# Scoring two units ahead of attending instead of one, with four squares in memory

**Profiler page.** How to read it: one execution, slowest core, us unless ns; L and a number is a source line. 1 busy time by engine, 2 the same in 40 slices (tenths; PEclk the granted TensorE clock), 3 DMA queues, 4 the chain that set the end, 5 groups by cost and what they waited for, 6 DMA issues and landing times.

```text
span 3381.1 us, 40014 instructions
## 1 busy us (share of the span) xinstructions
PE 3016.6 (89%) x12864; PEld 2438.1 (72%) x12864; DVE 2055.0 (61%) x2581; ACT 1490.3 (44%) x2126; POOL 1929.4 (57%) x1130
## 2 busy tenths in 40 slices
PE   6988898898998888988889888998899989899997
PEld 4777677776777767776777767777777777777775
DVE  5665656656566564656656656566565656656563
ACT  4544434445354353444535445353453534534453
POOL 4664656556465474655646556465564655647464
PEclk9999999999999999999999999999999999999999
DMA  7767777676776777767777676776767767677676
GB/s 275 226 187 249 220 218 229 187 250 212 238 221 189 253 207 239 220 187 253 207 240 223 192 243 200 243 229 190 243 206 241 223 192 242 207 251 218 203 215 183
DMA packets 265852, 748.57 MB, mean 221 GB/s; under 512 B 18720, under 2 KB 18720, under 8 KB 257312
## 3 DMA queue, kind: packets, MB, share of 16 engines
q1 hardware_dynamic: 265488, 745.61, 72.2%
q10 hardware_dynamic: 144, 0.01, 0.0%
HBM read 437.27 MB, written 308.28 MB: 221 GB/s over the span
## 4 chain that ended last, share of the span: by engine, by line
PE 38%; DMA 21%; issue 11%; DVE 10%; POOL 10%; ACT 5%; SPq 4%; DVEq 0%; POOLq 0%; ACTq 0%
PE ring L757 17%; DMA squares_dram<-blocks 12%; PE attended L757 11%; PE bank L757 10%; POOL turned L402 7%; DMA turned<-squares_dram 6%; DVE blocks L613 4%; SPq L292 4%; DMA rows<-x_dram 3%; ACT turned_hi L490 3%; DVE neg_max L605 2%; POOL x_in L391 2%; DVE rows L639 1%; ACT probs L484 1%; DVE v_lo L628 1%
## 5 line engine op out<-in xcount | busy, mean ns | idle before, releaser
L402 POOL TENSOR_TENSOR turned<-turned,turned_hi 128x1024 fp32r<-128x1024 f32 x512 | 1239.4, 2452 | 424.0 <-ACT turned_hi L490 423.9
L396 POOL TENSOR_SCALAR probs<-probs,row_scale 128x1024 f32<-128x1024 f32 x512 | 577.0, 1128 | 988.3 <-DVE row_scale L609 983.1
L757 PE MATMUL ring<-y_hi,w_now 128*128 128x512 f32 x3072 | 984.7, 395 | 44.1 <-DVEq L642 27.2
L484 ACT ACTIVATE probs<-bank,neg_max 128x1024 f32<-128x1024 f32 x512 | 572.2, 1118 | 1023.0 <-DVE neg_max L605 1022.7
L605 DVE TENSOR_REDUCE neg_max<-bank 128x1 f32<-128x1024 f32 x512 | 619.4, 1221 | 273.1 <-PE bank L757 252.2
L490 ACT ACTIVATE turned_hi<-turned 128x1024 fp32r<-128x1024 f32 x512 | 518.5, 1052 | 534.4 <-DMA turned<-squares_dram 534.2
L757 PEld LDWEIGHTS ring<-y_hi,w_now 128*128 128x128 f32 x3072 | 584.9, 190 | 174.0 <-issue 49.7
L613 DVE STREAM_TRANSPOSE blocks<-probs 128x1024 f32<-128x1024 f32 x512 | 618.6, 1228 | 38.7 <-DMA squares_dram<-blocks 28.0
L757 PE MATMUL attended<-turned_hi,v_hi 128*128 128x512 f32 x1024 | 437.0, 427 | 217.7 <-POOL turned L402 216.0
L757 PE MATMUL ring<-y_lo,w_now 128*128 128x512 f32 x1536 | 604.5, 394 | 0.0
L757 PE MATMUL bank<-k_hi,q_hi 128*128 128x512 f32 x1024 | 421.3, 411 | 71.2 <-ACT probs L484 66.7
(11 more groups left out here) (57 smaller groups left out, 2770.1 us busy)
## 6 DMA issues: line engine op xcount, KB each, us to landing
squares_dram<-blocks SPq DMA_DIRECT2D x512, 512.0 KB, 8.1
turned<-squares_dram SPq DMA_DIRECT2D x256, 1024.0 KB, 5.6
w_now<-w_split_dram SPq DMA_DIRECT2D x62, 1536.0 KB, 9.5
x_in<-x_dram SPq DMA_DIRECT2D x64, 512.0 KB, 10.7
rows<-x_dram SPq DMA_DIRECT2D x128, 256.0 KB, 5.5
out_dram<-rows SPq DMA_DIRECT2D x128, 256.0 KB, 2.1
w_split_dram<-w_now SPq DMA_DIRECT2D x2, 1536.0 KB, 9.1
blocks<-w_qkv_dram SPq DMA_DIRECT2D x2, 768.0 KB, 8.2
```

What stands on the lines that cost most here:

```text
L396: pool.tensor_scalar(probs[:, t, :], probs[:, t, :], row_scale[:, t:t + 1], 1.0, ALU.mult, ALU.mult).then_inc(probs_ready, 1)
L402: pool.tensor_tensor(turned[:, :, pair, :], turned[:, :, pair, :].bitcast(F32), turned_hi[:, :, pair, :].bitcast(F32), ALU.subtract).then_ ...
L484: act.activation(probs[:, t, :], scores_of(t), ACT.Exp, bias=neg_max[:, t:t + 1], accum_out=row_sum[:, t:t + 1]).then_inc(exp_ready, 1)
L757: done = nc.tensor.matmul(psum, left, right, start=(m == 0), stop=(m == final))
```

**Old kernel.**

- time, median of 3 runs: 3380.39 us (3376.43 to 3386.6)
- profiled execution: time / span: 3382.85 us / 3381.1 us
- mean granted TensorE clock in it, as a share of full speed: 0.953
- TensorE busy, matmuls: 3016.6 us (89%), 12,864
- VectorE, ScalarE, GpSimd busy: 2055.0 (61%), 1490.3 (44%), 1929.4 us (57%)
- DMA queue of SyncE, share of 16 engines: 72.2%, 745.61 MB
- chain that ended last: PE 38%, DMA 21%, issue 11%, DVE 10%, POOL 10%, ACT 5%

**Task.**

```python
mean = jnp.mean(x, axis=(1, 2, 3), keepdims=True)
var = jnp.var(x, axis=(1, 2, 3), keepdims=True)
y = (x - mean) / jnp.sqrt(var + EPS)
y = y * gn_weight[None, :, None, None] + gn_bias[None, :, None, None]
y = y.reshape(b, c, s).transpose(0, 2, 1)
q, k, v = jnp.split(y @ qkv_w.T + qkv_b, 3, axis=-1)     # then split into heads
attn = jnp.einsum('bhqd,bhkd->bhqk', q, k) * scale
attn = jax.nn.softmax(attn, axis=-1)
o = jnp.einsum('bhqk,bhkd->bhqd', attn, v)
o = o.transpose(0, 2, 1, 3).reshape(b, s, c) @ out_w.T + out_b
return x + o.transpose(0, 2, 1).reshape(b, c, h, w)
```

**Modification.** TensorE scores unit s+2 in step s where it scored unit s+1, and begins unit s+3 where it began s+2. For that the squares lie in four slots, so that a unit's write and its read back are a step further apart. SyncE issues in step n first the two reads of unit n and then the write of unit n+2 (before: the write of unit n, then its reads); in step 8 the reload of the residual rows comes ahead of both reads. The projections to k, q and v of a head, the statistics and the normalisation of the next image come one step earlier, the transposition of v (`tv`) stays in its step, and the start computes three units of scores instead of two. Waits that named a unit name the new one.

The diff, cut to its core (prologues of the engines, and the last batch's cases, left out):

```diff
 NEXT = HEADS
+AHEAD = 2
 FIRST_RESULTS = [("mean", 0, 0), ("variance", 0, 0), ("k", 0, 0), ("k", 0, 1), ("q", 0, 0),
-                 ("vt", 0, 0), ("vt", 0, 1), ("q", 0, 1), ("tv", 0, 0), ("tv", 0, 1)]
+                 ("vt", 0, 0), ("vt", 0, 1), ("q", 0, 1), ("k", 1, 0), ("k", 1, 1), ("q", 1, 0),
+                 ("tv", 0, 0), ("tv", 0, 1)]
 
 
 def segment(s, last):
-    h = s // 2
-    if last and s >= 6:
-        return {6: [("tv", 3, 0), ("tv", 3, 1)], 7: [("project", 0, m) for m in range(CC)],
-                8: [("project", 1, m) for m in range(CC)]}[s]
-    keys = [("k", h + 1, 0), ("k", h + 1, 1), ("q", h + 1, 0)]
-    turned = [("tv", h, 0), ("tv", h, 1)]
-    if s == 0:
-        return keys
-    if s == 8:
+
+    turned = [("tv", s // 2, 0), ("tv", s // 2, 1)] if s % 2 == 0 and s > 0 and not (last and s == UNITS) else []
+    if s == UNITS:
         return turned + [("project", 1, m) for m in range(CC)]
-    if s % 2 == 0:
-        return turned + ([("variance", 0, 0)] if s == 4 and not last else []) + keys
-    mean = [("mean", 0, 0)] if s == 3 and not last else []
-    queries = [("vt", h + 1, 0), ("vt", h + 1, 1), ("q", h + 1, 1)]
-    return mean + queries + ([("project", 0, m) for m in range(CC)] if s == 7 else [])
+    h = (s + 3) // 2
+    if last and h >= HEADS:
+        keys = []
+    elif s % 2:
+        keys = [("k", h, 0), ("k", h, 1), ("q", h, 0)]
+    else:
+        keys = [("q", h, 1), ("vt", h, 0), ("vt", h, 1)]
+    before = [("mean", 0, 0)] if s == 3 and not last else []
+    after = [("variance", 0, 0)] if s == 3 and not last else []
+    return turned + before + keys + after + ([("project", 0, m) for m in range(CC)] if s == 7 else [])
 
 
 def in_order(last):
...
             def save_blocks(n):
                 for a in range(GROUPS):
                     sp.dma_start(
-                        squares[n % 2, :, a, :].rearrange("(g j) n -> j g n", g=GROUPS),
+                        squares[n % 4, :, a, :].rearrange("(g j) n -> j g n", g=GROUPS),
                         blocks[a * SQ:(a + 1) * SQ, :, :, :].rearrange("p g c n -> p g (c n)"),
                     ).then_inc(blocks_saved[n % 2], DMA_DONE)
 
@@ -298,7 +299,7 @@
                 tiles = slice(i * TILES, (i + 1) * TILES)
                 sp.dma_start(
                     turned[:, :, tiles, :].rearrange("p a c n -> p a (c n)").bitcast(F32),
-                    squares[n % 2, :, :, i * HALF:(i + 1) * HALF],
+                    squares[n % 4, :, :, i * HALF:(i + 1) * HALF],
                 ).then_inc(turned_landed[i][n % 2], DMA_DONE)
 
...
                     if n == UNITS:
                         for m in range(CC):
                             store(m, 0)
+                        for m in range(CC):
+                            load_rows(m, 0)
                     if n < UNITS or not last:
-                        sp.wait_ge(blocks_ready, TILES * UNITS * b + TILES * (n + 1))
-                        save_blocks(n)
                         sp.wait_ge(blocks_saved[n % 2], saved_by(b, n))
                         sp.sem_inc(sp_turn, 1)
                         sp.wait_ge(attend_done, PAIRS * (UNITS * b + n - 1) + 2)
                         load_turned(0, n)
-                    if n == UNITS:
-                        for m in range(CC):
-                            load_rows(m, 0)
-                    if n < UNITS or not last:
                         sp.wait_ge(attend_done, PAIRS * (UNITS * b + n))
                         load_turned(1, n)
-                    if n == 2:
-                        load_weights(3, place.count(("q", 1, 1)))
-                    if n in (4, 6) and not last:
-                        load_weights(n // 2 + 2, place.count(("q", n // 2, 1)))
+                    if n == 1:
+                        load_weights(3, place.count(("vt", 1, 1)))
+                    if n in (3, 5) and not last:
+                        load_weights((n + 5) // 2, place.count(("vt", (n + 1) // 2, 1)))
+                    if n + AHEAD < UNITS or not last:
+                        sp.wait_ge(blocks_ready, TILES * UNITS * b + TILES * (n + AHEAD + 1))
+                        save_blocks(n + AHEAD)
...
             def batch(b, last):
                 for s in range(1, UNITS + 1):
-                    here, ahead = UNITS * b + s, UNITS * b + s + 1
-                    scored = s < UNITS - 1 or not last
+                    here, ahead = UNITS * b + s, UNITS * b + s + AHEAD
+                    scored = s + AHEAD < UNITS or not last
                     attends = s < UNITS or not last
                     if scored:
                         for t in range(TILES):
@@ -432,16 +433,16 @@
                     if attends:
                         low_part(here, 0)
                         low_part(here, 1)
-                    if s == 5 and not last:
+                    if s == 4 and not last:
                         normalise(2)
                     if attends:
                         low_part(here, 2)
                         low_part(here, 3)
-                    if s == 4 and not last:
+                    if s == 3 and not last:
                         gains(b + 1)
                         normalise(0)
                         normalise(1)
-                    if s == 5 and not last:
+                    if s == 4 and not last:
                         normalise(3)
 
...
                 for s in range(1, UNITS + 1):
-                    ahead = UNITS * b + s + 1
-                    scored = s < UNITS - 1 or not last
+                    ahead = UNITS * b + s + AHEAD
+                    scored = s + AHEAD < UNITS or not last
                     attends = s < UNITS or not last
                     split = [r for r in segment(s, last) if two_parts(r)]
                     if scored:
                         exponential(ahead, 0)
                         exponential(ahead, 1)
                     o_part(b, s - 1)
-                    if s % 2 == 0 and split:
-                        high(place, split.pop(0))
+                    while split and split[0][0] == "tv":
                         high(place, split.pop(0))
                     if scored:
                         exponential(ahead, 2)
@@ -540,18 +539,18 @@
                     if attends:
                         high_part(b, s, 0)
                         high_part(b, s, 1)
-                    if len(split) > 1:
+                    if split:
                         high(place, split.pop(0))
                     if attends:
                         high_part(b, s, 2)
-                    if len(split) > 1:
+                    if split:
                         high(place, split.pop(0))
                     if attends:
                         high_part(b, s, 3)
                     for result in split:
                         high(place, result)
-                    if s == 5 and not last:
-                        act.wait_ge(ring_ready, place.count(("q", 3, 1)))
+                    if s == 4 and not last:
+                        act.wait_ge(ring_ready, place.count(("vt", 3, 1)))
                         for c in range(CC):
                             y_part(b + 1, c)
 
...
                     if results and results[0][0] == "mean":
-                        whole_mean(b + 1, place)
-                        results.pop(0)
-                    if results and results[0][0] == "variance":
-                        whole_variance(b + 1, place)
-                        results.pop(0)
+                        finish_next()
                     if scored:
-                        saved(b, s)
-                        turn(ahead, 0)
-                    if results:
-                        finish(place, results.pop(0), b)
-                    if scored:
-                        turn(ahead, 1)
-                        turn(ahead, 2)
-                    if results:
-                        finish(place, results.pop(0), b)
-                    if scored:
-                        turn(ahead, 3)
-                    for result in results:
-                        finish(place, result, b)
+                        saved(b, s + AHEAD - 1)
+                    for t in range(TILES):
+                        if scored:
+                            turn(ahead, t)
+                        if t < TILES - 1 and results:
+                            finish_next()
+                    while results:
+                        finish_next()
                     if s in (1, 2) and not last:
                         partition_statistics(b + 1, 2 * s - 2)
                         partition_statistics(b + 1, 2 * s - 1)
                     if s == 2 and not last:
                         gather_statistics(b + 1)
-                    if s == 5 and not last:
+                    if s == 4 and not last:
                         for c in range(CC):
                             y_part(b + 1, c)
 
...
                 def fill(result):
                     kind, h, n = result
```

(88 more changed lines are left out.)

**Forecast.** The prediction took TensorE to bound the kernel, its matmuls fitting in at most 2,916 us. Savings of about 185 (attending's wait), 60 (busy time) and 45 us (other idle) made 3,380 - 290 = 3,090 us, range 2,970 to 3,240.

**Effect.** The kernel now needs 4.7% more time.

The changed kernel takes 3539.71 us (median of 3, 3534.67 to 3541.37); its ratio to the kernel before is 1.0466, 95% interval 1.0435 to 1.0496. It is slower, by some 159 us.

A forecast was written before the change was run, and what follows sets the result against it.

The forecast's parts named there:

- 290 us: Whole kernel: total predicted saving, about 185 us of attending's wait, some 60 of busy time and about 45 of other idle.
- TensorE sets the pace: TensorE, whole kernel: 12,864 matmuls fit in at most 2,916 us; the profile shows 3,016.6 us busy and 364 us idle.
- Write and read leave the path: Squares' round trip through memory, about 21 us from last transposition to attending: one more whole unit takes write and read off.
- What stays is the read after the previous attending, hidden by scores and three fills: Path to attending: read, high and low parts remain, some 10 us, with scores and three fills of 2.72 us to hide it.
- Some 185 of 216 us of attending's wait go: TensorE's attending: of its 216.0 us wait for GpSimd's low part, about 185 us would go.
- Some 60 us of busy time go, as the clock rises: TensorE: of the 100 us by which busy time exceeds 2,916, some 60 go, as fewer waits lower the clock.
- About 45 us of other idle go: TensorE: of the other 148 us idle, about 45 go, the reload of the residual rows being earlier.
- The strongest way to be slower: Single block buffer: transpositions, issue, write and two reads loop in 26.9 us a unit, giving 3,440 us; chance of slower 0.06.

**Why the prediction was wrong.**

The forecast was 3,090 us, 8.6% faster; the kernel took 3539.71 us, 4.66% slower.

**The main cause** is a part of the change that the forecast passed over: in every second step it moved q ahead of the two halves of v, and in every step it put a low part behind each of the first three transpositions (before: behind the first and the third). q has a high part on ScalarE, which stands there behind the high part of the half that was read back; v has none. So VectorE's transpositions came to wait for the read in the steps with v too, where before they could do so only in the steps with k. That closed a loop without TensorE: write, read behind it in SyncE's one order, high part, q's high part, q's low part, transpositions, next write, 23.47 us in a unit of the chain. With this order undone and all else as changed the kernel took 3334.82 us; with this order alone put into the kernel before, it took 3668.19 us. The swap of q and v and the places of the low parts went together in both runs, so how the harm splits between them is not shown.

The traces show the same step by step (medians by unit, over twelve images from the third on). From the start of a unit's first transposition to the end of its fourth passed 5.9 to 7.1 us in seven of the eight units of an image before the change, 11.1 to 17.9 us in six of the eight after it, 5.9 to 7.9 us in seven with the order undone, and 4.6 us in all with the four transpositions ahead of the low parts. From one write to the next passed 23.6 to 23.7 us in five of the eight steps of the changed kernel; with the order undone the same five took 18.7 to 18.9 us with v and 22.9 to 23.1 us with k. The other three steps of the changed kernel took 29.0, 30.3 and 40.3 us; in the image from 1427 us on, the normalisation, the output's projection and its stores stand in the chain there.

Ratios to the kernel before:

| | one unit ahead | two units ahead, the rest of the change with it |
|---|---|---|
| old order of q, v and the low parts | 1 | 0.981 |
| new order | 1.079 | 1.0466 (the change) |
| all four transpositions first | 0.9638 | 0.9416 |

The order costs 6.7% (1.0466 / 0.981) with two units ahead and 7.9% with one; the second unit ahead, with the rest of the change, gains 1.9%, 3.0% (1.0466 / 1.079) and 2.3% (0.9416 / 0.9638) by row, or 64, 110 and 75 us by the differences of the ratios. The loss is the first less the second. So the forecast would have been missed without the order as well: it priced the second unit at 290 us.

Point by point:

- *TensorE sets the pace.* In the changed kernel it has 33% of the chain (38% before). In five of the eight steps of an image writes followed each other at the length of the loop above, and TensorE, with the same 12,864 matmuls, ended up with 485.7 us of idle time instead of 364.
- *Write and read leave the path*, since a square has one whole unit more. This is the step that failed. The forecast followed the data to attending and gave that path more time; it did not ask what else waits for the read. ScalarE's program has k's and q's high parts behind it, so a late read holds VectorE and the next write. The write (12% of the chain before) left it, the read took 27% of it (6% before).
- *What stays is the read after the previous attending, hidden by scores and three fills.* SyncE did not get to the read then: in its order a unit's reads follow the next unit's write, and it stood 1,882.5 us waiting for transpositions and 64.0 us for attending. The read also landed 10.6 us after issue (median), for 5.6 before: 95 of the 128 first reads were issued with a write still under way, before the change none. With the reads issued by ScalarE the kernel took 3362.3 us; with the first read ahead of the write in SyncE's order 3297.78 us. Both show that the read's place is a link of the loop.
- *Some 185 of 216 us of attending's wait go.* 193.4 us remained, in two waits (115.8 for the low part, 77.6 for the high part), of 217.2 for both before. With the transpositions ahead of the low parts 60.1 us remained, 157 us less than before. But the same edit with one unit ahead left 134.2 us: 83 of the 157 us were owed to the order in VectorE, which the forecast had not seen, and not to the short distance.
- *Some 60 us of busy time go, as the clock rises.* TensorE was busy 30.6 us longer, at a mean granted clock of 0.95 (0.953 before). In the run with the transpositions first it was busy 2950.7 us, 65.9 us less than before, at 0.973: the size fits a kernel whose waits do go.
- *About 45 us of other idle go.* VectorE's wait for the reloaded residual rows did go (59.7 us before, none after). But new waits came instead, 80.2 us of them for weights: k of head 2 moved one step forward, the load of its weights stayed at the image's start. With them loaded in step 6 the kernel took 3481.9 us, 2.0% less than the changed kernel by the ratios. Even with the transpositions first the idle time outside attending's waits was 38 us longer than before, not 45 us shorter.
- *The strongest way to be slower* named the block buffer's loop, 26.9 us a unit and 3,440 us. A loop through the writes was right, but not this one: VectorE waited only 18.4 us for the block buffer, less than the 28.0 us before. Its sum also put the two reads end to end, 11 us, where both had landed 8.1 us after the first one's issue when they were issued back to back (median, kernel before); and the 11.1 us that the forecast gives for a square's landing run to the issue of the read, the landing itself came after 10.95. VectorE waited for ScalarE: 290.2 us before q's low part and 353.0 us before k's, with 261.7 and 122.4 us in the kernel before.

What is not shown by a time of its own is the link through ScalarE. Taking k and q ahead of the read halves there put the read out of the chain (1% for 27%), but attending then waited 234.0 us for the low part, and the kernel still took 3501.42 us. Nor did a run take the read order, the weights and the transpositions together, so how much of the forecast's 290 us is to be had stays open; the best run, transpositions first, had 197 us by its ratio (5.84% of 3380.39).

**What to carry to other kernels.**

When a transfer is given more time, list every engine whose program has something behind the wait for it, and follow those to the issue of the next transfer: a loop that closes through program orders can set the pace, however far apart producer and consumer stand. In an engine's order, put the work that starts a transfer ahead of work that waits for another engine. A list whose items are swapped (q ahead of v) can change which engines wait for which, so price each item by what it waits for, not by its length. And before a wait is put down to a short distance, ask what a new order at the old distance would give: here it gave 3.6%, and the second unit 1.9 to 3.0%.

**What the runs showed of the hardware.**

A read that is issued while a write is under way lands much later than one issued after the write has landed, and the engine that issues it hardly changes this. The median landing of a unit's first read was 5.5 us in the kernel before and 6.5 us with that read put ahead of the write (none of the 128 issued under a write), 10.3 us in the changed kernel (95 of 128 under a write) and 10.0 us from ScalarE's queue (92 of its 127). Over both reads the medians are 5.6, 8.9, 10.6 and 10.0 us.

SyncE's issue of a read takes longer right behind the issue of its own write. The timeline of the kernel before, and of the changed kernel, each the issue of two reads:

```profile
1197.04 1.20 SPq L299 DMA_DIRECT2D turned<-squares_dram  x2
```

```profile
1673.84 4.49 SPq L300 DMA_DIRECT2D turned<-squares_dram  x2
```

The same two instructions take SyncE 1.20 us after the write has landed and 4.49 us right behind its issue. ScalarE, with SyncE's write under way in 92 of 127 cases, took 0.53 us (median) for each of the two: in these runs the longer issue shows only behind a write of the same queue. In the chain of the changed kernel the first issue of a write took 0.33 us, the fourth 2.06 us.
